# Batch 0's score stacks built by TensorE, with its lead-in reordered

## The chip, the cores and the metric

The kernel runs on one core of a Trainium2 chip. The metric is the device time of one execution in microseconds (us); three runs of the kernel before gave 1087.51 to 1088.48, median 1087.85. A core has four engines that compute (TensorE, VectorE, ScalarE, GpSimd), SyncE, which here only issues DMAs, and DMA engines that move data. Each engine works through its own instructions in program order and waits for others by semaphores.

## The reference

The input is x, 8 batches of 512 tokens with 256 features, all float32. One layer is computed:

```
q, k, v = x Wq^T, x Wk^T, x Wv^T        # 32 query heads, 8 key/value heads, head size 8
q, k = rotary embedding of q, k
scores = q k^T / sqrt(8);  attn = softmax(scores) v        # 4 query heads share one key head
x = layernorm(x + attn Wo^T)
h = silu(x w_gate) * (x w_up)           # 1024 hidden features
h = in each group of 4 features, the 2 of largest magnitude, the others zero
out = layernorm(x + h w_down)
```

## The kernel before

**Batches and slots.** `steps()` runs over the batches from -1 to 8. A step has 32 slots of two half slots. In step s, stage B is the attention of batch s; stage A prepares batch s + 1 (rotation, transposes, splitting, stacks), stage Z projects batch s + 2 in part, and the second half of the layer of s - 1 and s runs beside (`units`). `MB_USES` says in which half slot each use of the PSUM bank `mb` stands: projections `qkv0` to `qkv3`, transposes of features `pT0` (first half of the queries), `pT1` (keys), `pT2` (second half of the queries), transposes of maxima `mt0` to `mt3`, and others.

**Scores with float32 precision.** Features are split into a high part (`feat_hi`, in the type float32r that TensorE reads at full rate) and a rest (`feat_lo`). A stack holds, for a head in each of four groups of 32 rows, rows of 8 features: for queries high, high, rest; for keys high, rest, high; so one matmul over 24 rows adds up the three products. Rows 24 and 25 of a query stack take the row maxima, as two parts, and the keys have -1 there. Stacks are `q_stack` (8 places: 0 to 3 from the first half of the queries, 4 to 7 from the second) and `k_stack` (2 places). They are built by DMAs, in `send_q` and `send_k`, from `feat_hi` and `feat_lo`: 6 for each half of the queries and each pair of groups, 6 for the keys and each pair. SyncE issues them; of batch 0, ScalarE issues the first six.

**Two passes over the scores.** First come the maxima: `max_scores` writes a 128x512 tile of scores into one of three banks `ps_m`, and VectorE reduces it in `row_maximum` (L1044). A batch has 128 such tiles, in four quarters of 32; `max_tile` says which rows, place and query tile each one is. After a quarter GpSimd splits the 128x32 maxima (`split_maxima`), TensorE transposes them (`mt0` to `mt3`, L694), ScalarE copies them to `max_T` (L915), and SyncE sends them into the stack (`move_maxima`, L531). Then `key_scores` (L611) makes scores less the maxima, ScalarE takes the exponential (L883), and `values` (L627) multiplies by v. The maxima pass is 12 slots ahead of the key scores (`LEAD`), so that in step -1 slots 20 to 31 hold only the first 48 maxima tiles of batch 0, and the first key scores are slot 0 of step 0.

**The lead-in.** Step -1 starts with the loads, 20 fillers (matmuls whose result nobody reads, L583), four projections of batch 0 (L669), 16 fillers, then `pT0`, `pT1`, `pT2`, then 56 fillers, then the maxima, with 5 fillers in each half slot, the projections `qkv0` and `qkv1` of batch 1 (three slots later than in other steps), and `mt0` behind slot 28, second half. Rotation is done by VectorE for the first half of the queries and by GpSimd for keys and the other half (`rotate`, L441 to L446); splitting by VectorE (`split`, L455 and L457). GpSimd then builds v, splits the weights `wqkv` and x of batch 1, casts the gate and up weights (L1397) and subtracts to get their rests (L1400). The first exponential waits for these (`weights_split`), as they were loaded into `prob`.

**Order on SyncE in a step** (lines 533 to 568): x of one unit in, maxima 1, xT of the next batch, then the first half of the queries, the keys, maxima 2, x out and in, the second half of the queries, maxima 3 and 0, x out.

Of the kernel before, what the change touches and what calls it, by code (L numbers as in the profile page):

```python
# [87 lines left out]
FILL_START, FILL_QKV, FILL_WAIT, FILL_MAX, FILL_KEY = 20, 16, 56, 5, 6  # L88
# [27 lines left out]
def key_tile(slot, i):  # L116

    eight = slot // 4 % 4
    return 2 * eight + i % 2, i // 2, slot % 4, slot // 16

# [118 lines left out]
def layer_kernel(nc, x, xT, wqkv, wo, wg, wu, wd, ident, cos, sin, out):  # L239
    nc.disable_value_cache = True  # L240
    with ExitStack() as ctx:
# [80 lines left out]

        early_in = sem("early_in")
# [26 lines left out]
        stack_in = [[sem(f"stack_in{half}{pair}") for pair in range(2)] for half in range(2)]  # L350
        scored = sem("scored")
# [50 lines left out]

        def end_bank(n):
# [44 lines left out]
        def split(eng, ops, b, u):  # L448
# [3 lines left out]
            for pair in range(2):  # L452
                eng.wait_ge(stack_in[u // Q1][pair], b.count(STACK_IN[u // Q1], 0))
# [53 lines left out]
        def _(sp):  # L507
# [26 lines left out]
            for step in steps():  # L534
# [8 lines left out]
                if bA.real:  # L543
                    sp.wait_ge(stack_set, 2)
                    sp.wait_ge(pv_done, bA.plus(-2).count(32, 32))
                    if bA.first == 0:

                        send_k(sp, bA, 0)
                        send_q(sp, bA, 0, 1)
                        send_k(sp, bA, 1)  # L550
                    else:
                        for pair in range(2):
                            send_q(sp, bA, 0, pair)
                        for pair in range(2):
                            send_k(sp, bA, pair)
                if bB.real:
                    move_maxima(step, bB, 2)
                if bF.real:
# [3 lines left out]
                if bA.real:  # L562
# [16 lines left out]
        def _(pe):  # L579
# [9 lines left out]
            def max_scores(b, n):  # L589

                g, place, qt = max_tile(n)
                if n in (0, 16, 32, 48):
                    pe.wait_ge(stack_in[n // 32][n // 16 % 2], b.count(STACK_IN[n // 32], STACK_IN[n // 32]))
# [37 lines left out]
            def side_mb(step, name, b):  # L631
# [4 lines left out]
                elif not (name.startswith("qkv") and b.r is None and b.first == 0):  # L636
# [38 lines left out]
                elif name.startswith("pT"):  # L675
# [11 lines left out]
                    for tt in range(TT):  # L687
                        mm = nc.tensor.transpose(mb[0:w, tt * P:(tt + 1) * P], qk[:, tt, at:at + w], id_f[:])  # L688
# [46 lines left out]

            def burst(step, slot, half):
# [11 lines left out]
            for step in steps():  # L748
# [790 lines left out]
```

## Time and profile before

| | |
|---|---|
| median of three runs | 1087.85 us |
| profiled execution | 1088.81 us |
| its span | 1087.0 us |
| TensorE matmul busy | 1035.9 us, 95% |
| VectorE busy | 908.5 us, 84% |
| ScalarE busy | 710.1 us, 65% |
| GpSimd busy | 496.2 us, 46% |
| mean granted clock of TensorE | 0.994 of full speed |
| first maxima matmul, first key score matmul | 30.73 us, 63.71 us |

The span is the time from the first to the last instruction of the profiled execution; 1.8 us lie around it. In the rows, PE is TensorE's matmuls and PEld its weight loads, DVE is VectorE, ACT ScalarE, POOL GpSimd, and SPq SyncE's queue. L12 is line 12 of the kernel. A bracket at the end of a row of a timeline gives the idle time of the engine before it and what ended it; "issue" means that the profile shows nothing it waited for. Times are from the start of the span.

### The profile page before, as it was taken

The numbers are of one execution on the slowest core, as the hardware profiler recorded it, in microseconds if no ns is written. First come the engines' busy times: TensorE is split into PE (matmuls) and PEld (weight loads), VectorE is DVE, ScalarE is ACT, GpSimd is POOL, SyncE is SP. The second block draws the span as 40 slices with busy tenths as digits, with TensorE's granted clock in tenths as the row PEclk, the third lists the DMA queues.
The fourth block names the chain that finished last, engine by engine and source line by source line (L and its number), as shares of the span: only waits on it lengthen the run. The fifth ranks groups of instructions, "written<-read, shape, count | busy, mean of one in ns | idle before, by whom it ended". The sixth has DMA issues, their size and how long they took to land.

```text
span 1087.0 us, 19812 instructions
## 1 busy us (share of the span) xinstructions
PE 1035.9 (95%) x7252; PEld 578.1 (53%) x7252; DVE 908.5 (84%) x1831; ACT 710.1 (65%) x1031; POOL 496.2 (46%) x733
## 2 busy tenths in 40 slices
PE   7998999999999999999999999999999999999997
PEld 6754445454555545454555545455554545455467
DVE  3787779899898989889898989989898988989267
ACT  2046667676677767676777766777676767676652
POOL 5513101846157451865237451765239261523325
PEclk8999999999999999999999999999999999999999
DMA  5401400041001400032001500023000410000000
GB/s 202 53 2 39 67 2 12 21 73 24 21 6 37 75 2 22 21 56 41 3 20 31 79 8 23 22 36 60 1 22 2 78 18 22 2 2 21 2 21 21
DMA packets 22385, 34.54 MB, mean 32 GB/s; under 512 B 3600, under 2 KB 12944, under 8 KB 21904
## 3 DMA queue, kind: packets, MB, share of 16 engines
q1 hardware_dynamic: 21904, 32.75, 15.2%
q8 instruction: 58, 0.95, 0.4%
q10 hardware_dynamic: 384, 0.52, 0.2%
q14 instruction: 39, 0.32, 0.1%
HBM read 12.29 MB, written 4.19 MB: 15 GB/s over the span
## 4 chain that ended last, share of the span: by engine, by line
PE 73%; ACT 19%; issue 4%; DVE 1%; POOL 1%; DMA 1%; SPq 0%; ACTq 0%; POOLq 0%; DVEq 0%
PE ps_s L611 21%; ACT prob L883 17%; PE ps_o L627 10%; PE ma L731 9%; PE ma L719 6%; PE ma L720 5%; PE ma L721 4%; PE mb L673 3%; PE ma L705 3%; PE ma L583 2%; PE ps_m L597 2%; PE mb L688 1%; PE mb L694 1%; PE mb L650 1%; PE mb L643 1%
## 5 line engine op out<-in xcount | busy, mean ns | idle before, releaser
L1044 DVE TENSOR_REDUCE row_max<-ps_m 128x1 f32<-128x512 f32 x1024 | 661.3, 683 | 111.3 <-PE ps_m L597 109.0
L883 ACT ACTIVATE prob<-ps_s 128x1024 f32<-128x1024 f32 x512 | 525.0, 1025 | 272.4 <-PE ps_s L611 261.3
L611 PE MATMUL ps_s<-q_stack,k_stack 26*128 26x512 f32 x1024 | 265.7, 494 | 34.5 <-ACT prob L883 24.8
L627 PE MATMUL ps_o<-prob,v_aug 128*32 128x512 f32 x2048 | 272.8, 605 | 0.0
L611 PEld LDWEIGHTS ps_s<-q_stack,k_stack 26*128 26x128 f32 x1024 | 104.4, 181 | 314.6 <-ACT prob L883 249.6
L597 PE MATMUL ps_m<-k_stack,q_stack 24*128 24x512 f32 x1024 | 257.0, 494 | 0.3
L719 PE MATMUL ma<-feat_rest,wgu_sb 128*128 128x256 f32 x472 | 144.8, 307 | 0.0
L720 PE MATMUL ma<-feat_high,wgu_sb 128*128 128x256 f32 x472 | 132.4, 281 | 0.0
L721 PE MATMUL ma<-feat_high,wgu_sb 128*128 128x256 f32 x472 | 132.1, 280 | 0.0
L731 PE MATMUL ma<-wd_sb,hid 128*128 128x256 f32 x448 | 115.4, 395 | 0.0
L719 PEld LDWEIGHTS ma<-feat_rest,wgu_sb 128*128 128x128 f32 x472 | 88.6, 188 | 29.1 <-DVE hid L1088 16.4
L474 POOL TENSOR_TENSOR wins<-beats 128x256 bf16<-128x256 bf16 x28 | 18.8, 672 | 181.4 <-DVE beats L1103 181.4
L1375 POOL TENSOR_TENSOR hid<-wins,hid 128x256 f32<-128x256 bf16 x112 | 85.7, 793 | 33.3 <-DVE wins L1110 33.3
L597 PEld LDWEIGHTS ps_m<-k_stack,q_stack 24*128 24x128 f32 x1024 | 96.9, 181 | 6.0 <-DVE row_max L1044 3.8
L731 PEld LDWEIGHTS ma<-wd_sb,hid 128*128 128x128 f32 x448 | 79.3, 189 | 25.1 <-issue 17.1
L721 PEld LDWEIGHTS ma<-feat_high,wgu_sb 128*128 128x128 f32 x472 | 88.9, 188 | 0.0
L720 PEld LDWEIGHTS ma<-feat_high,wgu_sb 128*128 128x128 f32 x472 | 88.9, 188 | 0.0
L1343 POOL CAST max_part<-row_max 128x32 fp32r<-128x32 f32 x32 | 6.7, 208 | 139.1 <-issue 103.3
L627 PEld LDWEIGHTS ps_o<-prob,v_aug 128*32 128x32 f32 x2048 | 40.3, 108 | 55.4 <-issue 54.7
L951 ACT ACTIVATE gate<-ma 128x256 f32<-128x256 f32 x118 | 45.4, 385 | 24.7 <-PE ma L721 24.7
L583 PE MATMUL ma<-filler 128*128 128x256 f32 x344 | 58.2, 314 | 1.3 <-DVE filler L1030 1.3
L1085 DVE SCALAR_TENSOR_TENSOR gate<-gate,ma 128x256 f32<-128x256 f32 x118 | 48.5, 411 | 12.7 <-ACT gate L951 12.7
(184 smaller groups left out, 1217.8 us busy)
## 6 DMA issues: line engine op xcount, KB each, us to landing
q_stack<-feat_hi SPq DMA_DIRECT2D x124, 64.0 KB
xT_sb<-in_xT SPq DMA_DIRECT2D x8, 512.0 KB, 3.6
xr<-in_x SPq DMA_DIRECT2D x16, 256.0 KB, 2.9
q_stack<-feat_lo SPq DMA_DIRECT2D x62, 64.0 KB
out<-xr SPq DMA_DIRECT2D x15, 256.0 KB, 2.2
k_stack<-feat_hi SPq DMA_DIRECT2D x64, 32.0 KB
prob<-in_wg SPq DMA_DIRECT2D x1, 1024.0 KB, 6.2
prob<-in_wu SPq DMA_DIRECT2D x1, 1024.0 KB, 8.2
```

The costliest lines, as they stand in the source:

```text
L583: nc.tensor.matmul(bank[:, 0:HALF], filler[:, 0:P], filler[:, P:P + HALF], start=True, stop=True)
L597: nc.tensor.matmul(ps_m[:, max_bank(b, n), :], q_stack[b.parity][rows, place, qt * P:(qt + 1) * P], k_stack[b.parity][rows, place // 4, :] ...
L611: mm = nc.tensor.matmul(ps_s[:, n % 2, :], k_stack[b.parity][rows, g // GROUPS, kt * P:(kt + 1) * P], q_stack[b.parity][rows, place:place ...
L627: mm = nc.tensor.matmul(ps_o[32 * at:32 * at + 32, :], v_aug[b.parity][:, kt, g, :], prob[:, (4 * quad + i) % 8, :], start=(quad % 8 == 0) ...
L719: nc.tensor.matmul(out_, w_high, feat_rest[:, kc, :], start=(kc == 0), stop=False)
L720: nc.tensor.matmul(out_, w_rest, feat_high[:, kc, :], start=False, stop=False)
L721: mm = nc.tensor.matmul(out_, w_high, feat_high[:, kc, :], start=False, stop=(kc == KC - 1))
L731: mm = nc.tensor.matmul(ma[:, t * D:(t + 1) * D], hid[:, n, t * P:(t + 1) * P], wd_sb[:, n, :], start=(k == 0), stop=(k == 15))
L883: nc.scalar.activation(prob[:, at:at + 2, :], ps_s[:, :, :], ACT.Exp, scale=SCALE).then_inc(exp_done, 1)
L1044: nc.vector.tensor_reduce(row_max[:, q % 2, qt % 2, g, place % 4:place % 4 + 1], ps_m[:, max_bank(b, n), :], AX.X, ALU.max).then_inc(maxed, 1)
L1085: nc.vector.scalar_tensor_tensor(out=g, in0=g, scalar=1.0, in1=ma[:, 0:HALF], op0=ALU.add, op1=ALU.mult).then_inc(gate_made, 1)
L1375: nc.gpsimd.tensor_tensor(h, wins[:, t, j, :], h, ALU.mult).then_inc(sparse_made, 1)
```

## The change

Batch 0's stacks are made by TensorE instead of by DMAs. A stack place is two matmuls that add up in PSUM: `feat_hi` times one 0/1 matrix and `feat_lo` times another; the matrices (`perm`, 12 of 128x128) lie in the part of `wgu_sb` that the second rest of the gate and up weights takes later, and GpSimd makes them from the identity. Row 64 of the keys' high features is set to one, with a -1 in the matrix, for the keys' constant rows. ScalarE copies the results into the stacks, VectorE the first key stack. Three stacks come behind `pT1`, the other seven inside the first 17 half slots of maxima. `pT1` gets its own bank and needs no `mb_read`; ScalarE writes the high part of the first queries and keys from PSUM, VectorE subtracts from PSUM. `pT2` and the projections of batch 1 move back, the split of the second queries goes to GpSimd. Fillers: 28, 6, 4, and 2 or 5 in a half slot. `max_tile` goes through a quarter place by place. On SyncE, maxima 2 go ahead of the keys, in every step.

```diff
-FILL_START, FILL_QKV, FILL_WAIT, FILL_MAX, FILL_KEY = 20, 16, 56, 5, 6
+FILL_START, FILL_QKV, FILL_FEATURES, FILL_WAIT, FILL_MAX, FILL_KEY = 20, 28, 6, 4, 5, 6
...
-    return 2 * (m // 16) + m % 2, 4 * heads + e % 4, 2 * half + e // 4
+    return 2 * (m // 16) + m % 2, 4 * heads + e // 2, 2 * half + e % 2
...
+PERM_Q, PERM_K = (0, 4), (8, 10)
+FIRST_STACKS = (("q", 0, None), ("k", 0, None), ("q", 1, None), ("q", 2, 0), ("q", 3, 2),
+                ("q", 4, 8), ("k", 1, 9), ("q", 5, 12), ("q", 6, 14), ("q", 7, 16))
...
-            at = (at[0] + 3, at[1])
+            at = (at[0] + 7, at[1])
+        if step.first == -1 and name == "pT2":
+            at = (SLOTS - LEAD, 1)
...
+        perm = wgu_sb[:, 1, 1].rearrange("p k f m -> p (k f) m")
+        def stack_bank(n):
+            return (ps_s[:, 0, :], ps_s[:, 1, :])[n % 2]
...
-                    sp.wait_ge(stack_set, 2)
+                if bA.real and bA.first > 0:
+                    sp.wait_ge(stack_set, 1)
                     sp.wait_ge(pv_done, bA.plus(-2).count(32, 32))
-                    if bA.first == 0:
-                        send_k(sp, bA, 0)
-                        send_q(sp, bA, 0, 1)
-                        send_k(sp, bA, 1)
-                    else:
-                        for pair in range(2):
-                            send_q(sp, bA, 0, pair)
-                        for pair in range(2):
-                            send_k(sp, bA, pair)
+                    for pair in range(2):
+                        send_q(sp, bA, 0, pair)
                 if bB.real:
                     move_maxima(step, bB, 2)
+                if bA.real and bA.first > 0:
+                    for pair in range(2):
+                        send_k(sp, bA, pair)
...
             def max_scores(b, n):
-                if n in (0, 16, 32, 48):
+                if b.first == 0:
+                    if n == 0:
+                        pe.wait_ge(first_k_copied, 1)
+                    if n in (0, 4, 8, 12):
+                        pe.wait_ge(stack_copied, n // 4 + 1)
+                    if n in (32, 36, 40, 44):
+                        pe.wait_ge(stack_copied, (n - 32) // 4 + 6)
+                elif n in (0, 16, 32, 48):
...
+            def first_stack(n):
+                what, place, _ = FIRST_STACKS[n]
+                u = K0 if what == "k" else (Q0, Q1)[place // 4]
+                w = KV * HD + 1 if what == "k" else P
+                high, rest = (PERM_K[i] + place if what == "k" else PERM_Q[i] + place % 4 for i in range(2))
+                pe.wait_ge(perm_set, 1)
+                pe.wait_ge(split_made, u + 1)
+                if n == 3:
+                    pe.wait_ge(first_k_copied, 1)
+                elif n > 1:
+                    pe.wait_ge(stack_copied, 1 if n == 2 else n - 2)
+                nc.tensor.matmul(stack_bank(n), perm[0:w, high, :], feat_hi[0:w, u, :], start=True, stop=False)
+                w = min(w, KV * HD) if what == "k" else P
+                nc.tensor.matmul(stack_bank(n), perm[0:w, rest, :], feat_lo[0:w, u, :], start=False, stop=True).then_inc(perm_done, 1)
...
                         if first and slot >= SLOTS - LEAD:
-                            fill(FILL_MAX)
+                            for n, (_, _, behind) in enumerate(FIRST_STACKS):
+                                if behind == 2 * (slot - SLOTS + LEAD) + half:
+                                    first_stack(n)
+                            making = any(behind == 2 * (slot - SLOTS + LEAD) + half for _, _, behind in FIRST_STACKS)
+                            fill(2 if making or any(True for _ in mb_uses(step, slot, half)) else FILL_MAX)
...
+                            if first and name == "pT1":
+                                fill(FILL_FEATURES)
+                                for n in range(3):
+                                    first_stack(n)
...
+                    if b.first == 0 and u < Q1:
+                        nc.scalar.copy(feat_hi[0:w, u, :], features_bank(b, u)[0:w, :]).then_inc(high_cast, 1)
+                    else:
+                        nc.scalar.copy(feat_T[0:w, u, :], mb[0:w, :]).then_inc(mb_read, 1)
...
+            def copy_stack(n):
+                what, place, _ = FIRST_STACKS[n]
+                act.wait_ge(perm_done, n + 1)
+                act.sem_inc(passed, 1)
+                nc.scalar.copy((k_stack if what == "k" else q_stack)[0][:, place, :], stack_bank(n)).then_inc(stack_copied, 1)
...
                     rotate(dve, nc.vector, 0, first_q_step, 0)
-                    for u in range(CHUNKS):
-                        split(dve, nc.vector, step.plus(1), u)
+                    for u in (Q0, K0):
+                        w = KV * HD if u == K0 else P
+                        dve.wait_ge(high_cast, u + 1)
+                        dve.sem_inc(passed, 1)
+                        nc.vector.tensor_tensor(feat_lo[0:w, u, :], features_bank(step.plus(1), u)[0:w, :], feat_hi[0:w, u, :].bitcast(F32),
+                                                ALU.subtract).then_inc(split_made, 1)
+                    dve.wait_ge(split_made, 2)
+                    dve.sem_inc(mb_read, 2)
+                    dve.wait_ge(perm_done, 2)
+                    nc.vector.tensor_copy(k_stack[0][:, 0, :], stack_bank(1)).then_inc(first_k_copied, 1)
...
+            nc.gpsimd.memset(perm[:].bitcast(F32), 0.0).then_inc(perm_zeroed, 1)
...
             pool.wait_ge(early_in, 16 * 3)
+            for j in range(4):
+                q_id = id_f[:].rearrange("p (d j g) -> p j g d", d=HD, j=4)[:, j]
+                for n, row in ((PERM_Q[0] + j, 0), (PERM_Q[0] + j, HD), (PERM_Q[1] + j, 2 * HD)):
+                    nc.gpsimd.tensor_copy(perm[:, n, :].rearrange("p (g r) -> p g r", g=GROUPS)[:, :, row:row + HD], q_id)
...
                     rest_of_x()
+                    split(pool, nc.gpsimd, bA, Q1)
                     pool.wait_ge(weights_in, 16 * 4)
-                    pool.wait_ge(split_made, CHUNKS)
                     for r in range(2):
                         nc.gpsimd.tensor_copy(wgu_sb[:, 0, r], gu_in(r)).then_inc(weights_high, 1)
                     for r in range(2):
+                        if r == 1:
+                            pool.wait_ge(perm_done, len(FIRST_STACKS))
                         pool.wait_ge(weights_high, r + 1)
                         nc.gpsimd.tensor_tensor(wgu_sb[:, 1, r], gu_in(r), wgu_sb[:, 0, r].bitcast(F32),
                                                 ALU.subtract).then_inc(weights_split, 1)
```

The key matrices are copied in the same way as the query ones, three for each of two places, so that GpSimd makes 18 copies. ScalarE copies the stacks behind `pT1` and in the half slots in which they are made. The twelve DMAs of batch 0's second queries, which the cut leaves out, go too.

## Rows read from the trace of the kernel before

**Rows 1.** The page, part 1: busy time, share of the span and instructions.
```profile
PE 1035.9 (95%) x7252; PEld 578.1 (53%) x7252; DVE 908.5 (84%) x1831; ACT 710.1 (65%) x1031; POOL 496.2 (46%) x733
```

**Rows 2.** Timeline of TensorE, 0 to 32 us: start, duration, engine, line, operation, count.
```profile
6.88 1.56 PE L669 MATMUL mb<-wqkv_sb,xT_sb 128*128 128x384 f32 x4 [0.93 <-DMA sin_sb<-in_sin]
...
11.85 2.37 PE L583 MATMUL ma<-filler 128*128 128x256 f32 x16
16.05 0.64 PE L688 MATMUL mb<-id_f,qk 128*128 128x128 f32 x4 [1.84 <-DVE qk L446]
17.46 1.03 PE L688 MATMUL mb<-id_f,qk 128*64 128x128 f32 x4 [0.77 <-ACT feat_T L909]
...
21.58 9.22 PE L583 MATMUL ma<-filler 128*128 128x256 f32 x56
30.73 0.50 PE L597 MATMUL ps_m<-k_stack,q_stack 24*128 24x512 f32 x2
```

**Rows 3.** Timeline of GpSimd, ScalarE and VectorE, 0 to 33 us.
```profile
0.72 1.84 POOL L1314 MEMSET v_aug<- 128x1024 f32 x2 [0.29 <-POOLq L1530]
...
13.02 0.65 POOL L441 TENSOR_TENSOR rot_s<-qk,sin_sb 128x128 f32<-128x128 f32 x1 [10.14 <-issue]
...
15.33 1.05 POOL L446 TENSOR_TENSOR qk<-qk,rot_s 128x256 f32<-128x256 f32 x1
...
16.73 0.59 ACT L909 COPY feat_T<-mb 128x512 f32<-128x512 f32 x1 [3.85 <-PE mb L688]
...
18.04 1.43 DVE L457 TENSOR_TENSOR feat_lo<-feat_T,feat_hi 128x512 fp32r<-128x512 f32 x1
...
19.00 1.59 POOL L446 TENSOR_TENSOR qk<-qk,rot_s 128x512 f32<-128x512 f32 x1
...
25.42 0.69 DVE L457 TENSOR_TENSOR feat_lo<-feat_T,feat_hi 128x512 fp32r<-128x512 f32 x1
...
28.42 3.74 POOL L1397 CAST wgu_sb<-prob 128x2048 fp32r<-128x2048 f32 x2
```

**Rows 4.** Windows: stretch, length, busy (count) by engine, PEclk, DMA share, GB/s.
```profile
16.50:20.00 3.50, 1.23 (x6) 0.54 (x4) 2.48 (x3) 1.17 (x2) 3.32 (x4) 0.51 0.00 0
...
23.40:26.80 3.40, 3.40 (x18) 3.40 (x17) 1.12 (x2) 1.80 (x5) 1.76 (x2) 0.50 0.55 81
26.80:30.70 3.90, 3.90 (x34) 3.80 (x32) 0.00 (x0) 0.00 (x0) 3.90 (x3) 1.00 0.56 73
```

**Rows 5.** Timeline of TensorE and VectorE, 33 to 66 us.
```profile
33.36 0.18 PEld L597 LDWEIGHTS ps_m<-k_stack,q_stack 24*128 24x128 f32 x2 [0.20 <-DVE row_max L1044]
...
35.62 0.50 PE L597 MATMUL ps_m<-k_stack,q_stack 24*128 24x512 f32 x2
...
39.71 25.95 DVE L1044 TENSOR_REDUCE row_max<-ps_m 128x1 f32<-128x512 f32 x40 [0.99 <-PE ps_m L597]
```

**Rows 6.** Timeline, 54 to 67 us.
```profile
54.29 0.26 POOL L1345 TENSOR_TENSOR max_part<-row_max,max_part 128x32 fp32r<-128x32 f32 x1
...
55.83 0.38 PE L694 MATMUL mb<-id_f,max_part 128*32 128x128 f32 x2
...
63.71 0.50 PE L611 MATMUL ps_s<-q_stack,k_stack 26*128 26x512 f32 x1
...
66.15 1.03 ACT L883 ACTIVATE prob<-ps_s 128x1024 f32<-128x1024 f32 x1 [0.63 <-PE ps_s L611]
```

**Rows 7.** GpSimd by line and form, 0 to 64 us: busy us, mean ns.
```profile
L1400 POOL TENSOR_TENSOR wgu_sb<-prob,wgu_sb 128x2048 fp32r<-128x2048 f32 x2 | 9.1, 4585 | 0.0
...
L1331 POOL COPY v_aug<-v_raw 128x128 f32<-128x128 f32 x2 | 1.2, 630 | 0.0
...
L1343 POOL CAST max_part<-row_max 128x32 fp32r<-128x32 f32 x1 | 0.2, 212 | 12.7 <-DVE row_max L1044 12.7
```

**Rows 8.** Timeline of SyncE and TensorE, 353 to 367 us, batch 2.
```profile
360.88 1.16 SPq L531 DMA_DIRECT2D q_stack<-max_T  x2
...
366.42 0.18 PEld L611 LDWEIGHTS ps_s<-q_stack,k_stack 26*128 26x128 f32 x1 [1.12 <-issue]
```

More of the change, by code:

```diff
@@ L321, in qkv_bank, with features_bank @@
             return (mb, ps_o, ps_s[:, 0, :], ps_s[:, 1, :])[tt] if b.r is None and b.first == 0 else mb
+        def features_bank(b, u):
+            return ps_o if b.first == 0 and u == K0 else mb
         early_in = sem("early_in")
@@ L350, in layer_kernel @@
         stack_in = [[sem(f"stack_in{half}{pair}") for pair in range(2)] for half in range(2)]
+        perm_zeroed = sem("perm_zeroed")
+        perm_set, perm_done = sem("perm_set"), sem("perm_done")
+        stack_copied = sem("stack_copied")
+        first_k_copied = sem("first_k_copied")
         scored = sem("scored")
@@ L451, in split @@
             eng.wait_ge(mb_read, mb_count(b.plus(-LAG["A"]), f"pT{u}"))
-            for pair in range(2):
-                eng.wait_ge(stack_in[u // Q1][pair], b.count(STACK_IN[u // Q1], 0))
+            if b.first == 1:
+                eng.wait_ge(perm_done, len(FIRST_STACKS))
+            if b.first > 1:
+                for pair in range(2):
+                    eng.wait_ge(stack_in[u // Q1][pair], b.plus(-1).count(STACK_IN[u // Q1], 0))
             eng.sem_inc(passed, 1)
@@ L561, in _ @@
                     move_x(Unit(bB, 0), False)
-                if bA.real:
+                if bA.real and bA.first > 0:
                     for pair in range(2):
@@ L635, in side_mb @@
                     pe.wait_ge(ma_read, ma_free(Unit(b, name == "ott3"), "ott"))
-                elif not (name.startswith("qkv") and b.r is None and b.first == 0):
+                elif not ((name.startswith("qkv") or name == "pT1") and b.first == 0):
                     pe.wait_ge(mb_read, mb_count(step, name) - 1)
@@ L687, in side_mb @@
                     for tt in range(TT):
-                        mm = nc.tensor.transpose(mb[0:w, tt * P:(tt + 1) * P], qk[:, tt, at:at + w], id_f[:])
+                        mm = nc.tensor.transpose(features_bank(b, u)[0:w, tt * P:(tt + 1) * P], qk[:, tt, at:at + w], id_f[:])
                 else:
@@ L908, in side @@
                     act.wait_ge(split_made, b.count(CHUNKS, u + 1 - CHUNKS))
-                    nc.scalar.copy(feat_T[0:w, u, :], mb[0:w, :]).then_inc(mb_read, 1)
+                    if b.first == 0 and u < Q1:
+                        nc.scalar.copy(feat_hi[0:w, u, :], features_bank(b, u)[0:w, :]).then_inc(high_cast, 1)
+                    else:
+                        nc.scalar.copy(feat_T[0:w, u, :], mb[0:w, :]).then_inc(mb_read, 1)
                 elif name.startswith("mt"):
@@ L989, in _ @@
                                 side(step, name, b)
-                                if first and name == "pT1":
-                                    act.wait_ge(stack_set, 2)
-                                    send_q(act, b, 0, 0)
+                            if first and name == "pT1":
+                                copy_stack(0)
+                                copy_stack(2)
+                        if first and slot >= SLOTS - LEAD:
+                            for n, (_, _, behind) in enumerate(FIRST_STACKS):
+                                if behind == 2 * (slot - SLOTS + LEAD) + half:
+                                    copy_stack(n)
             def end_tanh(unit, f, n):
@@ L1030, in _ @@
             nc.vector.memset(filler[:].bitcast(F32), 1.0).then_inc(filler_set, 1)
-            for n in range(2):
-                nc.vector.memset(k_stack[n][:].bitcast(F32), -1.0).then_inc(stack_set, 1)
+            nc.vector.memset(k_stack[1][:].bitcast(F32), -1.0).then_inc(stack_set, 1)
             dve.wait_ge(wqkv_in, 16)
@@ L1321, in _ @@
             last.then_inc(consts_set, 1)
-            pool.wait_ge(early_in, 16 * 3)
+            nc.gpsimd.memset(perm[:].bitcast(F32), 0.0).then_inc(perm_zeroed, 1)
+            pool.wait_ge(perm_zeroed, 1)
+            nc.gpsimd.memset(feat_hi[KV * HD:KV * HD + 1, K0, :].bitcast(F32), 1.0).then_inc(perm_zeroed, 1)
+            pool.wait_ge(perm_zeroed, 2)
+            nc.gpsimd.memset(perm[KV * HD:KV * HD + 1, PERM_K[0]:PERM_K[0] + 2, :].bitcast(F32).rearrange("p n (g r) -> p n g r", g=GROUPS)
+                                    [:, :, :, SCORE_ROWS:ROWS], -1.0).then_inc(perm_zeroed, 1)
+            pool.wait_ge(perm_zeroed, 3)
+            pool.wait_ge(early_in, 16 * 3)
+            for j in range(4):
+                q_id = id_f[:].rearrange("p (d j g) -> p j g d", d=HD, j=4)[:, j]
+                for n, row in ((PERM_Q[0] + j, 0), (PERM_Q[0] + j, HD), (PERM_Q[1] + j, 2 * HD)):
+                    nc.gpsimd.tensor_copy(perm[:, n, :].rearrange("p (g r) -> p g r", g=GROUPS)[:, :, row:row + HD], q_id)
+            for h in range(2):
+                k_id = id_f[0:KV * HD, 0:KV * HD].rearrange("p (d h g) -> p h g d", d=HD, h=2)[:, h]
+                for n, row in ((PERM_K[0] + h, 0), (PERM_K[0] + h, 2 * HD), (PERM_K[1] + h, HD)):
+                    last = nc.gpsimd.tensor_copy(perm[0:KV * HD, n, :].rearrange("p (g r) -> p g r", g=GROUPS)[:, :, row:row + HD], k_id)
+            last.then_inc(perm_set, 1)
             def build_v(step, b):
```

5 lines of the change are left out of this document (2 added, 3 removed).

## The prediction

> **What bounds the kernel now.** I read the page first, then the lead-in engine by engine, then the places where the order of a queue is touched. Over the span TensorE is busy 95% [rows 1]; the change adds or removes next to nothing in the batches that make up most of it. It works on the stretch in front of the first key scores, which start at 63.71 us [rows 6]: no attention of batch 0 can begin before. So the question is when that row starts afterwards; everything behind it moves along.
>
> The stretch has two parts. The first ends where the first maxima matmuls start, at 30.73. TensorE issues them behind 56 fillers that began at 21.58 [rows 2], the cover for the 36 DMAs that build batch 0's stacks. The second is VectorE's: 40 maxima in 25.95 us, 0.649 each without a pause, so a half slot (two maxima) takes 1.29; TensorE waits 0.20 of each for VectorE, and only the two halves with a projection of the next batch are longer, 33.36 to 35.62, 2.26 us [rows 5].
>
> TensorE idles 1.84 us before 16.05 [rows 2]; from 16.5 to 26.8 the granted clock is 0.50 (1.2 GHz), 1.00 (2.4 GHz) behind it [rows 4]. That cost little so far: mainly fillers ran in it.
>
> **Part 1, the stacks by TensorE.** The first transposes keep their start, 16.05, since VectorE's rotation is untouched. The second waited for ScalarE's copy until 17.46 [rows 2]; now they have a bank of their own, and GpSimd's keys are rotated at 15.33 + 1.05 = 16.38 [rows 3], so they run from 16.7 to 17.3. Then 6 fillers: 32 of their loads take 3.80 at full clock, 0.12 each [rows 4], so 0.8 with the last one's end, to 18.1. ScalarE's copy of the queries (16.73, 0.59) now writes the high part itself, VectorE's cast goes, and its subtraction starts at 17.4. Its price lies between 0.69 (the later row) and 1.43 (this one, beside GpSimd) [rows 3]; I take 0.69, as one operand now lies in PSUM: done at 18.1, and the keys' at 18.8. The Trainium skill, page "SBUF — State Buffer", section "SBUF: two separate sides", says that a VectorE instruction with two SBUF inputs and a GpSimd one take turns at a shared port, each holding it to its end. By that rule the new form escapes the 1.43; by the row alone the stacks could start 0.7 later.
>
> A stack is two matmuls of 512 columns. No row shows one; six of 384 columns with their loads are what a half of 2.26 has over TensorE's own 1.29 - 0.20, 1.17, or 0.2 each [rows 5], so two take between 0.4 and 0.6 at full clock; I take 0.5. First stack 18.2 to 18.7, key stack to 19.3, VectorE's copy of it (0.69, as its other 512-column rows) to 20.1, ScalarE's copy of the first (0.59) to 19.4, third stack to 20.0, 4 fillers 0.5, a handover. First maxima at 20.7 instead of 30.73: **10.0 gained**.
>
> GpSimd gets three memsets and 18 small copies ahead of its rotation. Two memsets of 128x1024 took 1.84 [rows 3], so one of 2048 the same, to 4.7; the constants land before 6.88, when the first projection started [rows 2]. The copies have 32 elements: bounds 0 and 0.63 (128 elements, under contention), nearest the 0.21 of a 32-element cast [rows 7]. 18 x 0.21 = 3.8, ready at 10.7, and the rotation starts at 13.02 [rows 3]. The cover is 6.2 us, enough to 0.34 each. The key memset that VectorE drops, and the DMAs that leave the queues, had no waiter behind them.
>
> **Part 2, the halves.** The other seven stacks lie in halves 0 to 16, each in place of three fillers: 0.5 for 0.4, inside the 0.20 that TensorE has over. ScalarE, which copies them, is idle there. Queries 4 to 7 hang on GpSimd: rotation to 20.6, then values, weight parts and the rest of x, which ended at 28.42 [rows 3] and can't end later now, since ScalarE's x casts come earlier; then their split, by 512 of the 2048 elements of rows 3 and 7 a quarter of 1.9 and of 4.6, 1.6: at 30.0. The stack behind half 8 is due at 20.7 + 8 x 1.29 + 0.4 = 31.4: 1.4 of cover. The projections move to halves 10 and 12 with two fillers instead of five (2.26 - 0.4 = 1.86), one with a stack (2.4): excess over 1.29 is 0.6 + 1.1 = 1.7, against 2 x 0.97: **0.3 gained**.
>
> **Part 3, the transpose of the first quarter's maxima.** Here I see a new stall. GpSimd makes the second subtraction of the gate weights, 4.59 [rows 7], only after the tenth stack, behind half 16, and the split of the first maxima stands behind that in program order. Let t be the start of half 16, about 43. Tenth stack done at t + 1.0; subtraction to t + 5.6; split of the maxima, a cast of 0.21 and a subtraction of 0.26 [rows 6, 7], to t + 6.2; transpose, 0.3; half 18 at t + 6.6. TensorE waits in order, with every later matmul behind. Undisturbed, half 18 is at t + 2.6. Before, the split was done at 54.55 and TensorE came at 55.83 [rows 6]. **4.0 lost**. The weights are ready at t + 5.6, before the first exponential, and the maxima's DMA, sent at t + 7, has 7 us until the key row, as before.
>
> TensorE idles 4.2 us there, more than the 1.84 behind which the clock fell to 0.50 [rows 2, 4]. I expect it to fall again. At 0.50, 17 filler loads took 3.40 [rows 4], 0.20 each against 0.12, so a half costs 0.4 more in its five fillers and some 0.2 in its maxima, less the 0.20 of waiting: 0.4. If it lasts some 4 us, as dense fillers of 21.58 to 26.8 needed 5.2: 2.3 halves, **0.9 lost**; a whole stretch of 10 us as before costs 6 halves, 2.4.
>
> **Part 4, SyncE's order.** Third-quarter maxima are now sent ahead of the twelve key copies. Before they were sent from 360.88 to 362.04; the half that needs them starts its loads at 366.42, 4.4 us later, and its idle time is put down to issue, not to the DMA [rows 8]. So seven batches gain nothing; in batch 0, whose halves are shorter, I allow 0.1. The key copies wait for ScalarE's copy and go out later, by the 1.2 of issue and at worst two halves (4 us); they are due at slot 20, over 15 us behind. The second queries, sent after them, are due at slot 28. Nothing. The new order of maxima tiles changes neither rows nor banks.
>
> **Sum.** 10.0 + 0.3 - 4.0 - 0.9 = 5.4. The profiled execution took 1088.81 around a span of 1087.0; 1088.8 - 5.4 = 1083.4, and against the median of 1087.85, which lies 0.96 below it, 1082.5.
>
> **Rivals.**
> 1. The clock falls at 16.5 as before. For it: that row. Against it: 28 fillers reach 15.6 instead of 14.2 (16 took 2.37 us [rows 2]), and stacks follow from 18.2. Price: transposes 1.03 instead of 0.6, ten fillers 0.8, stacks at twice their time 1.3, less overlaps: 1.9; then the halves to 26.8, three of them with a stack or transposes, 0.4 each: 1.2. Gain 2.3: 1085.5. The Trainium skill, page "TensorE: Matmul & The Clock Gate", "Part 4: PE-mode transpose", says that the full clock does not engage for transposes. No row here separates that from the idle time; by it the rival gains weight, its price stays.
> 2. No stall at the transpose, and so no second fall, if the subtraction comes earlier than I read. Against it: its wait on the tenth stack. Gain 10.3: 1077.5.
> 3. GpSimd's 18 copies cost 0.63 each: 11.3, ready at 18.2; keys rotate 5.2 late, and the maxima with them: gain 0.2, 1087.6. It decides from 0.34 each.
> 4. Slower: the clock, once down at the stall, stays at 0.50 into the key slots. A half there lasts 1.66 between exponentials [rows 6] and holds, beside six fillers (6 x 0.08), score and value matmuls that double; some 0.8 more. Of the gain, 6.3 without the 0.9 would have to go: 2.4 before the key row and 5 such halves, 12 us; it decides from 25 us of half clock. With three stretches like the one seen, 30 us: 2.4 + 5.6 = 8.0, so 1.7 slower, 1089.5. For it: the stretch lasted 10.3 although work came. Against it: the work behind the stall is dense.
>
> **Chances.** Forecast 0.56 (its own range 1081 to 1084.5), rival 1 0.22, rival 2 0.09, rival 3 0.07, rival 4 0.06. A measurement tells 0.2%, 2.2 us, from none. Faster: 0.56 + 0.09 + 0.13, half of rival 1 and more = 0.78; same 0.16; slower 0.06. The range runs from 1080.0, a forecast without second fall and with a shorter stall, to 1086.5, rival 1 with a later start.
>
> **What would show it.** First maxima matmuls at 20.7 (22.6 if cold); granted clock 1.00 between 16.5 and 26.8; TensorE idle near 4 us ahead of the first transposes of maxima, with the 4.59 subtraction ending just before; clock 0.50 behind it; first key row at 58.3; the period from batch 1 on unchanged. A first key row later than 61.5, or a changed period, makes the prediction wrong.

## The result: 0.2% slower, and the profile after

The changed kernel takes 1091.82 us in the median of 20 runs, from 1088.92 to 1092.66; the kernel before takes 1087.87 in 20 runs made beside them. The ratio is 1.0023, with a 95% interval from 1.0015 to 1.0031. So it is slower, by about as much as a measurement of this kernel can tell from no change. The forecast was a gain of 5.4 us. The 20 runs lie in two groups: 8 of them between 1088.92 and 1090.27, with a mean granted clock of 0.989 to 0.990, and 12 between 1091.35 and 1092.66, with 0.985 to 0.987. The profiled execution belongs to the first: 1089.38 around a span of 1087.6, mean clock 0.99.

The page, part 1, and the clock row of its part 2 (one digit for 27 us), which answer to [rows 1]:

```profile
PE 1037.1 (95%) x7205; PEld 576.1 (53%) x7205; DVE 905.1 (83%) x1827; ACT 715.2 (66%) x1040; POOL 502.1 (46%) x756
...
PEclk9879999999999999999999999999999999999999
```

The busy times hardly differ. The clock digit shows where to look: 8 and 7 in the second and third slice, 27 to 82 us. The timeline of TensorE in the lead-in (start, duration, engine, line, operation, count, idle time before and its releaser):

```profile
16.21 0.63 PE L717 MATMUL mb<-id_f,qk 128*128 128x128 f32 x4 [0.97 <-DVE qk L470]
16.68 0.60 PE L717 MATMUL ps_o<-id_f,qk 128*64 128x128 f32 x4
...
18.45 0.47 PE L778 MATMUL ps_s<-feat_hi,wgu_sb 128*128 128x512 f32 x1 [0.46 <-DVE feat_lo L1236]
...
21.10 0.50 PE L626 MATMUL ps_m<-k_stack,q_stack 24*128 24x512 f32 x2
...
44.22 0.50 PE L626 MATMUL ps_m<-k_stack,q_stack 24*128 24x512 f32 x2
...
45.55 0.50 PE L626 MATMUL ps_m<-k_stack,q_stack 24*128 24x512 f32 x2
45.97 0.51 PE L605 MATMUL ma<-filler 128*128 128x256 f32 x2
...
50.56 0.58 PE L723 MATMUL mb<-id_f,max_part 128*32 128x128 f32 x2 [4.08 <-issue]
51.07 0.79 PE L626 MATMUL ps_m<-k_stack,q_stack 24*128 24x512 f32 x2
51.80 1.43 PE L605 MATMUL ma<-filler 128*128 128x256 f32 x5
53.16 0.79 PE L626 MATMUL ps_m<-k_stack,q_stack 24*128 24x512 f32 x2
...
63.59 0.79 PE L640 MATMUL ps_s<-q_stack,k_stack 26*128 26x512 f32 x1
...
65.90 0.79 PE L640 MATMUL ps_s<-q_stack,k_stack 26*128 26x512 f32 x1
...
68.21 0.49 PE L640 MATMUL ps_s<-q_stack,k_stack 26*128 26x512 f32 x1
```

The first maxima start at 21.10 instead of 30.73 [rows 2]: 9.63 gained. Then TensorE idles 4.08 ahead of the transposes of the first quarter's maxima (L723). Behind them the same pair of maxima matmuls takes 0.79 instead of 0.50, and the half slots come at a distance of 2.09 (51.07, 53.16) instead of 1.33 (44.22, 45.55). The first key row starts at 63.59, before at 63.71 [rows 6]: the whole gain is gone. The first key rows still take 0.79 and come 2.31 apart (63.59, 65.90, 68.21); before, a half there lasted 1.66. The exponentials start 0.05 later than before at slot 0, 0.98 later from slot 1 on, and 0.57 later at slot 8, since the kernel before has a longer half in between (its exponentials at 84.78 and 86.85) that absorbs 0.4. From there to the end they start 0.5 to 0.7 later.

The windows of the same kernel (stretch, length, busy time and count of TensorE's matmuls, its weight loads, VectorE, ScalarE and GpSimd, then the granted clock, DMA share and GB/s), which answer to [rows 4]:

```profile
16.50:26.80 10.30, 9.69 (x53) 6.54 (x50) 6.97 (x11) 5.11 (x11) 9.98 (x11) 1.00 0.01 2
37.90:47.90 10.00, 8.15 (x39) 5.30 (x39) 8.23 (x13) 2.20 (x5) 2.44 (x1) 0.99 0.01 2
47.90:58.10 10.20, 7.54 (x26) 4.74 (x26) 3.87 (x6) 0.36 (x1) 2.48 (x3) 0.50 0.01 3
58.10:68.40 10.30, 10.30 (x45) 7.42 (x43) 6.45 (x10) 2.05 (x2) 0.00 (x0) 0.51 0.00 0
68.50:80.00 11.50, 10.46 (x76) 5.16 (x73) 8.83 (x14) 8.16 (x11) 1.19 (x4) 1.00 0.01 3
```

Between 16.5 and 26.8 the clock is now full (2.4 GHz). It falls to half (1.2 GHz) at 47.7, some 1.2 us into the idle time that began at 46.48, and stays there until 68.1: 20.5 us, although matmuls fill all 10.30 us of the window up to 68.4.

The waits of TensorE, one row (who waits <- what ended it: us in all, count, longest), and the timeline of GpSimd and VectorE. They show what TensorE waited for, although the releaser reads "issue", and answer to [rows 3, 7]:

```profile
PE mb L723 <- issue: 4.1, 1, 4.1
```

```profile
6.35 2.19 POOL L1409 CAST wgu_sb<-id_f 128x32 fp32r<-128x32 f32 x12 [0.95 <-DMA sin_sb<-in_sin]
8.47 1.13 POOL L1413 CAST wgu_sb<-id_f 64x32 fp32r<-64x32 f32 x6
...
17.61 0.69 DVE L1236 TENSOR_TENSOR feat_lo<-mb,feat_hi 128x512 fp32r<-128x512 f32 x1 [1.65 <-ACT feat_hi L964]
...
45.46 4.51 POOL L1493 TENSOR_TENSOR wgu_sb<-prob,wgu_sb 128x2048 fp32r<-128x2048 f32 x1 [10.12 <-PE ps_s L780]
49.92 0.20 POOL L1435 CAST max_part<-row_max 128x32 fp32r<-128x32 f32 x1
50.21 0.25 POOL L1437 TENSOR_TENSOR max_part<-row_max,max_part 128x32 fp32r<-128x32 f32 x1
```

GpSimd waits 10.12 us for the tenth stack (L780), spends 4.51 on the second subtraction of the gate weights, and only then splits the maxima, which were complete before that subtraction began. The split ends at 50.46 and the transposes start at 50.56.

### The profile page after: what moved, and what is told of

Read it like the earlier page. It is cut to its first block, busy times and chain, and to the rows that moved or that the text cites. A ratio compares the mean times of both kernels' runs of the same rounds, so it can differ in the third digit from the quotient of the medians.

```text
span 1087.6 us, 19726 instructions
## 1 busy us (share of the span) xinstructions
PE 1037.1 (95%) x7205; PEld 576.1 (53%) x7205; DVE 905.1 (83%) x1827; ACT 715.2 (66%) x1040; POOL 502.1 (46%) x756
## 4 chain that ended last, share of the span: by engine, by line
PE 74%; ACT 19%; issue 4%; DVE 2%; POOL 0%; DMA 0%; SPq 0%; ACTq 0%; POOLq 0%; DVEq 0%
PE ps_s L640 21%; ACT prob L937 17%; PE ps_o L656 11%; PE ma L760 9%; PE ma L748 6%; PE ma L749 5%; PE ma L750 4%; PE mb L702 3%; PE ma L734 3%; PE ps_m L626 2%; PE ma L605 2%; PE mb L717 1%; PE mb L723 1%; PE mb L679 1%; PE mb L672 1%
## 5 line engine op out<-in xcount | busy, mean ns | idle before, releaser
L748 PEld LDWEIGHTS ma<-feat_rest,wgu_sb 128*128 128x128 f32 x472 | 88.7, 188 | 29.2 <-DVE hid L1155 16.5
L605 PE MATMUL ma<-filler 128*128 128x256 f32 x277 | 52.3, 330 | 1.3 <-DVE filler L1098 1.3
```

Of the source, the lines that this page charges most:

```text
L605: nc.tensor.matmul(bank[:, 0:HALF], filler[:, 0:P], filler[:, P:P + HALF], start=True, stop=True)
L748: nc.tensor.matmul(out_, w_high, feat_rest[:, kc, :], start=(kc == 0), stop=False)
```

## The experiments

Each comparison ran beside the kernel before on the same chip: its median was 1087.85 beside experiments 1, 2, 4 and 5, and 1087.43 to 1087.72 beside the others. "t" is the time at which the first key row starts, in the profiled execution (before 63.71, after 63.59).

**1. The split ahead of the subtraction.** If the stall costs its 4 us and also brings the clock down, this gains more than 4.

```diff
                     for r in range(2):
                         if r == 1:
+                            split_maxima(bM, 0, None)
                             pool.wait_ge(perm_done, len(FIRST_STACKS))
...
-                    if slot == 28 and bM.real:
+                    if slot == 28 and bM.real and not first:
```

> The changed kernel with one move on GpSimd: the split of the first quarter's maxima goes ahead of the second subtraction of the gate weights. Theory (the wait in program order makes the stall, and the stall the half clock behind it): the idle time of 4.08 us ahead of the first transposes of maxima is gone, the clock stays at 1.00, half 18 starts at 47.0 and the first key row at 54.7 instead of 63.6, the subtraction ends near 50, before the first exponential; median near 1079.5. Rival (the clock falls for another reason, such as the one-time gaps of the lead-in or the change of work in the half slots): the stall goes but the halves still last 2.09, first key row near 59 to 60, 1084 to 1085. Rival (a constant cost elsewhere): the key row moves but the time doesn't.

Measured: 1079.47 in the median of 10 runs, ratio 0.9939 (0.9916 to 0.9961), t = 54.24. The timeline of GpSimd and TensorE:

```profile
44.47 0.21 POOL L1435 CAST max_part<-row_max 128x32 fp32r<-128x32 f32 x1 [9.52 <-DVE row_max L1111]
45.09 4.58 POOL L1494 TENSOR_TENSOR wgu_sb<-prob,wgu_sb 128x2048 fp32r<-128x2048 f32 x1
45.95 0.38 PE L723 MATMUL mb<-id_f,max_part 128*32 128x128 f32 x2
...
54.24 0.49 PE L640 MATMUL ps_s<-q_stack,k_stack 26*128 26x512 f32 x1
```

The subtraction takes as long as before and nobody waits for it now. The order of two instructions on GpSimd decides 12 us. Eight of the ten runs lie at the median, but two took 1088.25 and 1088.81, at a mean clock of 0.986. Repeated:

> The kernel of e1_split_first once more, for how often it takes its other time: 2 of its 10 runs took 1088.3 and 1088.8 with a mean clock of 0.986, as the changed kernel has. Theory (the half slots with a stack and two fillers leave the clock near a fall even without the stall): again some runs in ten near 1088, the others at 1079.4. Rival (those two were chance disturbances, as a run of the kernel before at 1093.6 was): no run near 1088 with a clock of 0.986.

Measured: 1079.19 in 6 runs, ratio 0.9932 (0.9905 to 0.9959), one of them 1088.17 at 0.986. So, by the mean clock, in 3 of 16 runs a stretch of half clock came in without this stall: an estimate is 30 us (2 x (1 - 0.986) x the span). None of the three has a trace.

**2. Fillers in the stall.** `fill(32)` ahead of the transposes leaves the wait where it is and takes only TensorE's idleness.

```diff
+                                if first and name == "mt0":
+                                    fill(32)
```

> The changed kernel with 32 fillers on TensorE ahead of the first transposes of maxima, where it idles 4.08 us. 32 x 0.13 = 4.2, so they fill the wait and add at most 0.2. Theory (idle time lets the clock fall): clock stays at 1.00, halves behind it last 1.3, first key row at 51.1 + 6 x 1.29 = 58.8, median near 1083.5. Rival (the clock falls whether TensorE idles there or not, or the halves of 2.09 have another cause): first key row at 63.6 and 1089 to 1092 as the changed kernel.

Measured: 1083.48 in 10 runs, ratio 0.9965 (0.9947 to 0.9984), t = 58.47. The timeline of TensorE:

```profile
50.42 0.38 PE L723 MATMUL mb<-id_f,max_part 128*32 128x128 f32 x2 [0.33 <-issue]
...
58.47 0.49 PE L640 MATMUL ps_s<-q_stack,k_stack 26*128 26x512 f32 x1
```

The transposes start when they did in the changed kernel (50.42 against 50.56), and the key row comes 5.12 earlier (63.59 - 58.47). Two of the ten runs lie apart, 1086.28 at a mean clock of 0.996 and 1093.07 at 0.988, so here too the clock can fall without idle time at this place. So the 12 us split into 4.0 of waiting (1083.48 - 1079.47) and 8.3 of half clock (1091.82 - 1083.48; 5.9 against the profiled 1089.38).

**3. Fillers behind the stall.** The fillers go directly behind the transposes: the idle time stays and dense work follows it.

```diff
+                                if first and name == "mt0":
+                                    fill(30)
```

> The changed kernel with 30 fillers on TensorE right behind the first transposes of maxima, so behind its stall of 4.08 us and not in it. At half clock they take 30 x 0.20 = 6.0. The stretches at half clock seen so far: 10.2 or less in the kernel before and in its variants, where dense fillers from 21 us on lie in them; 20.5 to 37.6 or more where maxima half slots of 2.09 lie in them, though TensorE is busy throughout. Theory (dense fillers bring the clock back and the maxima half slots, with their 24-row matmuls and the gaps at their edges, do not): the clock rises within some 6 to 10 us of the stall, the six half slots behind the fillers last 1.3, first key row at 51.1 + 5 to 6 + 7.8 = 64 to 65, then at full clock; 1088.5 to 1090, with no runs near 1092. Rival (the stretch has a fixed length of 20 us or more once it has begun): the fillers add their 6 us, first key row near 69.5, 1095 to 1098.

Measured: 1088.93 in 10 runs, ratio 1.0013 (1.0003 to 1.0023), t = 63.60. The timeline, and the windows:

```profile
50.23 0.58 PE L723 MATMUL mb<-id_f,max_part 128*32 128x128 f32 x2 [4.08 <-issue]
50.47 5.49 PE L605 MATMUL ma<-filler 128*128 128x256 f32 x30
55.88 0.50 PE L626 MATMUL ps_m<-k_stack,q_stack 24*128 24x512 f32 x2
57.16 0.50 PE L626 MATMUL ps_m<-k_stack,q_stack 24*128 24x512 f32 x2
...
63.60 0.49 PE L640 MATMUL ps_s<-q_stack,k_stack 26*128 26x512 f32 x1
```

```profile
47.50:54.10 6.60, 3.87 (x19) 3.84 (x20) 0.00 (x0) 0.36 (x1) 2.55 (x3) 0.50 0.03 7
54.20:64.00 9.80, 9.63 (x61) 6.86 (x59) 7.49 (x12) 0.00 (x0) 0.00 (x0) 1.00 0.00 0
```

The same idle time, but the half clock ends after 6.8 us (47.4 to 54.2), 3.7 us into the dense 128-row fillers, and the six halves last 1.29 each. The fillers cost about what the clock gives back, so nothing is won before the key row; the group near 1092 is gone (no run above 1090.65; mean clock 0.996 or 0.997 in nine of ten, 0.993 in one), which fits key rows at full clock in nearly all of them.

**4. No fillers in the last six halves.** 0 for 5 fillers from slot 29 on, so that a cold half is shorter.

> The changed kernel without the 5 fillers in each of the six half slots behind the stall (slots 29 to 31). The stall stays. Theory (at half clock it is five fillers of 0.27 each that make TensorE the bound there): the halves go back to VectorE's 1.3 although the clock is at 0.50, first key row near 59.0; but the clock stays low for as long or longer and the key slots pay, so the time lands between 1084 and 1089. Rival (the maxima matmuls or VectorE are slow there by themselves): halves stay near 2.09 and the key row at 63.6. Rival (without fillers the clock stays down far into the key slots): slower than the changed kernel, above 1092.

Measured: 1088.16 in 10 runs, 0.9996 (0.9984 to 1.0008). Windows:

```profile
34.00:43.00 9.00, 8.65 (x45) 5.83 (x45) 6.84 (x12) 2.66 (x7) 0.82 (x1) 1.00 0.00 0
43.00:70.00 27.00, 19.32 (x71) 10.51 (x70) 16.41 (x26) 5.04 (x6) 4.91 (x3) 0.50 0.01 2
```

The last halves took 1.54 to 1.67 instead of 2.09, and the first key row started at 60.18 (its fellows at 61.16). But the half clock lasted 27.3 us, to 70.3, and took it back in the key slots, where halves took 2.30. Here the clock was already down at 43, 4.8 us ahead of the stall (3.30, from 47.78), in a stretch whose code does not differ from the changed kernel.

**5. The order of SyncE alone**, in the kernel before:

```diff
-                        for pair in range(2):
-                            send_k(sp, bA, pair)
...
+                if bA.real and bA.first > 0:
+                    for pair in range(2):
+                        send_k(sp, bA, pair)
```

> The kernel before with SyncE's new order alone: third quarter's maxima ahead of the next keys, in every step from batch 1's keys on. Theory: no wait hung on it, 1087.8, within 0.3 of the kernel before. Rival (the key copies, now later, or the stores behind them are late for somebody): about 0.1 per batch or more, 1088.5. Rival (the old order did cost): 1087.0 or less.

Measured: 1087.59 in 12 runs, 0.9996 (0.9986 to 1.0005). Nothing, either way.

**6. The stall alone**, in the kernel before: its second subtraction is held back until 33 maxima are made, which puts it in front of the split.

```diff
                     for r in range(2):
+                        if r == 1:
+                            pool.wait_ge(maxed, 33)
```

> The kernel before with the stall alone: GpSimd's second subtraction of the gate weights waits until 33 maxima of batch 0 are made, so that the split of the first quarter's maxima comes 4.6 us late, as in the changed kernel; nothing else is changed. Theory (the stall by itself costs its 4 us and lets the clock fall, also where every half slot has its 5 fillers): TensorE idles near 4 us ahead of the first transposes of maxima, the halves behind it last 2.09, first key row at 63.7 + 4.0 + 6 x 0.8 = 72.5, median 1096 to 1098. Rival (the stall costs its time only; the clock falls in the changed kernel for its thinner half slots): first key row at 67.7, median 1091.8.

Measured: 1099.95 in 4 runs, 1.0106 (1.0089 to 1.0123), t = 71.78. The timeline of TensorE:

```profile
58.74 0.59 PE L694 MATMUL mb<-id_f,max_part 128*32 128x128 f32 x2 [3.83 <-issue]
59.26 0.79 PE L597 MATMUL ps_m<-k_stack,q_stack 24*128 24x512 f32 x2
61.34 0.79 PE L597 MATMUL ps_m<-k_stack,q_stack 24*128 24x512 f32 x2
...
71.78 0.79 PE L611 MATMUL ps_s<-q_stack,k_stack 26*128 26x512 f32 x1
```

The same picture in a kernel that has nothing else of the change: an idle time of 3.83, then halves of 2.08, half clock from 58.0 to 78.5, again 20.5 us. I had it 2 to 4 us too cheap. With that idle time filled as well:

> The kernel of e5_stall_in_before (1099.95, 12.2 above the kernel before) with 30 fillers on TensorE ahead of the first transposes of maxima, where it idled 3.83 us. Theory (4 of the 12 are the wait itself, 8 are the half clock behind it): no fall, half slots of 1.29, first key row near 67.5, median 1091.5 to 1092. Rival (the late transposes delay something else, as the weights or the maxima's DMA): 1096 or more although the clock stays up.

Measured: 1092.35 in 4 runs, 1.0044 (1.0029 to 1.0059), t = 67.65. So the half clock is worth 7.6 (1099.95 - 1092.35), and the wait the 4.8 by which this kernel lies above the kernel before.

**7. What keeps the clock up in the halves.** Three variants of the first experiment. Three fillers instead of two in the halves that make a stack or hold transposes:

> The kernel of e1_split_first with three fillers instead of two in the half slots that hold a stack, transposes or a projection. Theory (those half slots are what is left that lets the clock fall): hardly any run near 1088, and the common time is up to 0.3 later, 1079.5 to 1080. Rival (the falls have nothing to do with them): as many near 1088 as in e1_again. Rival (TensorE becomes the bound in these ten half slots): 10 x 0.13 = 1.3 later, 1080.8.

Measured: 1080.57 in 5 runs, 0.993 (0.9916 to 0.9943), t = 55.78, 1.1 to 1.4 above the first experiment; none of the five fell (mean clocks 0.999 and 1.000). No fillers there at all:

> The kernel of e1_split_first with no filler, instead of two, in the half slots that hold a stack, transposes or a projection. 3 of 16 runs of e1_split_first took 1088 at a clock of 0.986, none of 5 with three fillers there. Theory (these thin half slots are what lets the clock fall there, 3 of 16 times): most runs fall, 1087 to 1090 with a clock near 0.986, and the profile shows the fall between 30 and 50 us. Rival (those three were chance, as single runs of the kernel before at 1091 to 1093): most runs at 1078.5 to 1079.5, up to 0.7 faster than with two fillers, as two half slots with a projection get shorter.

Measured: 1088.73 in 10 runs, from 1082.74 to 1098.81, with mean clocks from 0.993 to 0.972, so all ten had a stretch of half clock, by the estimate above from some 15 to 60 us long. In its profile:

```profile
24.00:34.20 10.20, 9.81 (x47) 5.62 (x47) 10.05 (x17) 1.37 (x3) 10.12 (x6) 1.00 0.00 0
34.30:75.10 40.80, 39.68 (x135) 24.46 (x136) 23.96 (x38) 8.03 (x14) 6.04 (x4) 0.50 0.00 1
75.20:85.00 9.80, 9.20 (x68) 4.30 (x66) 7.29 (x12) 7.00 (x11) 3.05 (x6) 0.99 0.01 3
```

And fewer fillers in the lead-in, 16 instead of 28 behind the projections and none instead of 6 behind the transposes:

> The kernel of e1_split_first with the lead-in's fillers as before: 16 instead of 28 behind the first projections and none instead of 6 behind the second transposes. Theory (it was the idle time there that let the clock fall at 16.5 in the kernel before): the clock falls to 0.50 near 16.5 again, three stacks and the first maxima half slots run at it, first maxima at 22.5 to 23 instead of 20.7 to 21.1, half slots of 2.1 instead of 1.3 until it rises, 3 to 6 us lost: 1082.5 to 1085.5. Rival (the stacks' matmuls keep it up): first maxima 0.5 earlier or the same, 1079.

Measured: 1100.38 in 4 runs (1093.38, 1093.51 and twice 1107.24), 1.0116 (1.0048 to 1.0183), far above what either theory gave. The profiled run is the one of 1093.51. A row of its timeline, and a window:

```profile
15.70 0.63 PE L717 MATMUL mb<-id_f,qk 128*128 128x128 f32 x4 [2.42 <-DVE qk L470]
```

```profile
16.30:53.60 37.30, 36.34 (x109) 23.94 (x107) 18.77 (x29) 7.03 (x15) 18.24 (x13) 0.50 0.00 0
```

Behind 2.42 us without a matmul the clock is down from 16.4 to 54.0, through the stacks and the first 13 halves of maxima, with matmuls in 36.34 of the 37.30 us of the window. I had priced it by the 10.3 us of [rows 4]. The two runs of 1107.24 had mean clocks of 0.966 and 0.968, so longer stretches still, and have no trace.

**8. The changed kernel again.**

> The changed kernel once more, for a second profile: of its first 20 runs 12 took about 1092 with a mean clock of 0.987, 8 about 1089 with 0.989 to 0.990, and the profile is of the second kind. Theory (the two times are two lengths of the stretch at half clock behind the stall): times in the same two groups, and a profile of the 1092 kind shows the stretch longer than 20.5 us or a second one, with the key slots in it at 2.3 us a half instead of 1.66. Rival (the two groups differ in something other than the clock): equal stretches in both.

Measured: 1091.37 in 6 runs, 1.0027 (1.0013 to 1.0042). Its profiled run took 1093.42: there everything was 2.1 us later from the loads on (first maxima 23.18, idle 4.07), the key row came at 65.69, and the half clock lasted 23.9 us, from 51.5 to 75.4. Two of the six runs (1090.52, 1091.01) lie between the two groups of the first 20.

## Why the prediction was wrong

**Where the steps held.** Part 1: the first maxima came at 21.10, predicted 20.7. GpSimd's 18 copies took 3.32 (predicted 3.8) and were ready at 9.6. The subtraction from a PSUM bank took 0.69 while GpSimd was at work, where [rows 3] have 1.43 for two SBUF operands; this trace agrees with what the prediction drew from the Trainium skill, page "SBUF — State Buffer", section "SBUF: two separate sides". Rival 1 did not come about: the clock stayed up at 16.5, and the transposes took 0.63 and 0.60 at full clock, the second set 1.03 at half clock before [rows 2]. The Trainium skill, page "TensorE: Matmul & The Clock Gate", "Part 4: PE-mode transpose", by which the rival had gained weight, says that the full clock does not engage for transposes. Here eight in a row ran at a granted clock of 1.00; whether transposes alone would raise or hold it, no run here shows. The idle time ahead of the maxima's transposes was 4.08, predicted 4.2, for the reason given. Part 4 is nothing, by experiment 5; in the changed kernel the maxima of batch 2 are sent at 355.37, before at 360.88 [rows 8], and the half that needs them still starts 0.70 later than before, the constant offset:

```profile
355.37 1.16 SPq L558 DMA_DIRECT2D q_stack<-max_T  x2
...
367.12 0.18 PEld L640 LDWEIGHTS ps_s<-q_stack,k_stack 26*128 26x128 f32 x1 [1.11 <-issue]
```

**Where they failed.** The sum went wrong in two terms.

The small one is Part 2. It gave 0.3 gained; from the first maxima to the end of half 17 the trace has 25.38 us (21.10 to 46.48), before 25.10 (30.73 to 55.83): 0.3 lost. The prediction gave the key stack's half the usual 1.29, and it took 1.72 (32.96 to 34.68), as the next start came 0.42 behind its second matmul, and 0.23 in a query stack. That is 0.4 of the 0.6 by which the term is off:

```profile
32.96 0.50 PE L626 MATMUL ps_m<-k_stack,q_stack 24*128 24x512 f32 x2
33.39 0.50 PE L778 MATMUL ps_s<-feat_hi,wgu_sb 65*128 65x512 f32 x1
33.82 0.49 PE L780 MATMUL ps_s<-feat_lo,wgu_sb 64*128 64x512 f32 x1
34.24 0.50 PE L605 MATMUL ma<-filler 128*128 128x256 f32 x2
34.68 0.50 PE L626 MATMUL ps_m<-k_stack,q_stack 24*128 24x512 f32 x2
```

The rest is that the prediction took 0.20 of idle time in each half as room on TensorE for the stacks. That 0.20 is idle time of the weight loads [rows 5]. The matmuls have hardly any: two maxima at 0.43 and five fillers at 0.84 fill the 1.28 of a half (at half clock 0.73 and 1.36, the rows at 51.07 to 53.16), and the halves with a query stack and no projection took 1.31 to 1.34. Experiment 7 shows it from the other side: one filler more in the stack halves cost 1.1 to 1.4 us in all.

The large one is Part 3, the price of the half clock. The clock fell where the prediction said, but "some 4 us" were 20.5, and a half cost 0.81 more (2.09 against 1.28), not 0.4. Both errors have a row behind them. The 0.4 used the same weight-load idle time of 0.20 as slack, and it had the fillers at 0.4 more and the maxima at 0.2, where they took 0.52 and 0.30. The length was taken from the dense fillers of 21.58 to 26.8 [rows 2, 4]; behind the stall come half slots of thin matmuls (24 rows) with five fillers, and in such halves, or with fewer fillers, the clock stayed down for 20 to 41 us (experiments 4, 6, 7, 8), while with dense fillers in the same place it was back after 6.8 (experiment 3). The failed step in numbers: 6 x 0.81 = 4.9 and 0.2 for the transposes instead of 0.9, and 0.6 in the key rows. From the trace: 9.6 - 0.3 - 4.1 - 5.1 = 0.1 at the key row, less 0.6: half a microsecond lost, which is the profiled 1089.38 against 1088.81. The medians lie 3.95 apart. Of the rest, 0.94 is that the kernel before was profiled in a run above its median, and 2.44 that the changed kernel's median lies in its upper group.

Rival 4 was the one that came, with the right mechanism and too little chance. It put its deciding point at 25 us of half clock, by the 0.4; with the sizes seen, the six halves and the transposes take 5.1 of its 6.3, some 16 us after the clock's fall (47.7 to 63.59), and two key halves of 2.3 the rest, so that it decides at some 20. "The work behind the stall is dense" was its counter-argument, and it looked at busy time alone. The runs near 1092, 3 us above the profiled one, have no traces, and a longer stretch explains them in part at most. An estimate from the mean clocks (0.987 in 11 of the 12, 0.989 to 0.990 in the lower group) gives 5 to 6 us more of half clock; in key halves of 2.31 instead of 1.66 that is some 1.6 us, of 2.7 between the groups. The one trace of a run above 1091, of experiment 8 (1093.42), has 3.4 us more of half clock, and a start 2.1 late as well.

**What the wait and the clock are worth** is shown twice, independently: 4.0 and 8.3 in the changed kernel (experiments 1 and 2), 4.8 and 7.6 in the kernel before (experiment 6). The wait has a direct figure too: the key row comes 4.23 earlier in experiment 1 than in experiment 2 (58.47 - 54.24). The version of the first experiment is the best: 1079.3, 8.4 us or 0.8% under the kernel before, apart from the 3 of 16 runs near 1088. It keeps the 9.6 to 10.0 of Part 1.

**Open.** Why 3 of 16 runs of that version still had a low mean clock: that thin halves bring it on is suggested by experiment 7 (ten of ten fell without fillers, none of five with one more), but no such run of it has a profile, and five runs do not exclude 3 in 16. How much of the changed kernel's half clock would come without its stall is open for the same reason. Why the length of a stretch differs from run to run, and what separates the two groups of the changed kernel. What made the clock fall at 43 in experiment 4, where TensorE had not idled for more than 0.35 us. The last variant of experiment 7 took fillers away in two places of the lead-in at once, so it does not tell which of them mattered. The new order of the maxima tiles was not tried alone.

## What to carry to other kernels

A new wait has two prices: its own length, and what TensorE's clock does behind it; take the second from what follows the wait, not from the length of an earlier stretch with other work in it. Idle time of weight loads is no room for matmuls: add up the matmuls of the period first. And before an operation on an in-order engine gets a new wait, look at what stands behind it: here a cheap split behind a 4.5 us subtraction, and swapping the two was worth 12 us.

## What the runs showed of the hardware

After TensorE had idled 4.08 us the granted clock stayed at 0.50 for 20.5 us, with matmuls in all of the time between the transposes and the first key row; behind 2.42 us of idle time (thin lead-in, experiment 7), for 37.5 us, with matmuls in 97% of it. It came back soonest where fillers of 128 rows and 256 columns stood in a row: after 6.8 us in experiment 3, and after 6.8 to 10.2 us in the lead-ins of the kernel before and its variants. In the other traces it came back in the key slots, and with the thin lead-in in the maxima, behind a projection. It also fell without an idle time of TensorE above 0.5 us, in halves with few fillers (at 34.5 us in experiment 7 without fillers, for 41 us; at 43 in experiment 4, for 27.3). The changed kernel's own stretch measured 20.5 and 23.9 us in its two traces. Its first 20 runs lay between 1088.92 and 1092.66, in two groups; of the 20 runs of the kernel before beside them, 17 lay between 1087.16 and 1088.49, the other three up to 1090.27.
